# Level tables with the level innermost, and eight feed-forward layers in one stretch behind the choices

### What does this kernel compute?

```python
def balanced_assignment(scores):
    T, E = scores.shape
    C = T // E
    taken = jnp.zeros((T,), dtype=bool)
    parts = []
    for e in range(E):
        s = jnp.where(taken, -jnp.inf, scores[:, e])
        _, idx = jax.lax.top_k(s, C)
        parts.append(idx)
        taken = taken.at[idx].set(True)
    return jnp.concatenate(parts)
...
routed = feat[sort_by_expert].reshape(E, C, D)
h = layer_norm(routed, ln_g, ln_b)
h = jax.nn.gelu(jnp.einsum('ecd,edf->ecf', h, w1) + b1[:, None, :])
h = jnp.einsum('ecf,efd->ecd', h, w2) + b2[:, None, :]
out = routed + h
```

### What does the change do?

The tables get the level as their innermost dimension: VectorE still writes them level by level, into five raw buffers, and ScalarE copies each digit's table into its place in the other order. VectorE's raw tables from the second on are made ahead of the first expert's rounds one by one, and the first expert's counts wait for the copies. The feed-forward layers no longer stand between the rounds; all eight come in one stretch behind the last choice, with the lists of the last two experts inside the first two layers. GpSimd issues all eight gathers ahead of the eight scatters.

```diff
-        GROUPS = ((0, 2), (2, 4), (4, 7))
-        ladder = [flat[:, 0:(LEVELS[g[0]] + 1) * (g[1] - g[0]) * SR * NT].rearrange(
-            "p (j r e i) -> p j r e i", j=LEVELS[g[0]] + 1, r=g[1] - g[0], e=SR)
-            for g, flat in zip(GROUPS, (flat_qs, flat_ks, flat_v9))]
...
+        ladder = [carve(flat, at, STEPS[r]).rearrange("p (e i j) -> p e i j", e=SR, i=NT)
+                  for r, (flat, at) in enumerate(
+                      [(flat_qs, 0), (flat_qs, SR * NT * 32), (flat_ks, 0), (flat_ks, SR * NT * 32),
+                       (flat_v9, 0), (flat_v9, SR * NT * 16), (flat_v9, SR * NT * 32)])]
+        BUILT = ((0, 2), (2, 3), (3, 4), (4, 6), (6, 7))
+        flat_parts = parts[:].rearrange("p a b c -> p (a b c)")
+        raw = [carve(flat, at, STEPS[r0], r1 - r0).rearrange("p (j r x) -> p j r x", j=STEPS[r0], r=r1 - r0)
+               for (r0, r1), (flat, at) in zip(BUILT, (
+                   (flat_pb.bitcast(BF16), 0), (xT[:].bitcast(BF16), 0),
+                   (vb[:].rearrange("p a b h c -> p (a b h c)").bitcast(BF16), 0), (flat_parts, 0),
+                   (flat_v9, SR * NT * 48)))]
...
                 pe.wait_ge(cnt_ready[1], (RND + 1) * e + r + 1)
+                if e == 0:
+                    pe.wait_ge(ladder_ready, r + 1)
                 for i in range(NT):
                     mm = pe.matmul(reached(r), live[:, r, 1 + i:2 + i].to_broadcast([P, P]),
-                                   rungs(r, e, i), start=i == 0, stop=r == 0 and i == NT - 1)
+                                   ladder[r][:, e, i, :], start=i == 0, stop=r == 0 and i == NT - 1)
...
                     if r == 5 and e >= 1:
                         late_table(e - 1)
-                    if e >= 3:
-                        if r < 3:
-                            late_hidden(e - 3, r + 1)
-                        else:
-                            late_outputs(e - 3, r - 3)
-                    if r == 4 and e >= 2:
-                        late_rows_in(e - 2)
-                    if r == 5 and e >= 1:
+                    if r == 6 and e >= 1:
                         late_list(e - 1)
                 left_over(e)
                 tie_order(e)
-                if e >= 2:
-                    late_hidden(e - 2, 0)
...
+            def all_experts():
+
                 places(E - 2)
                 places(E - 1)
+                late_rows_in(0)
+                for n in range(E):
+                    for c in range(FC):
+                        late_hidden(n, c)
+                    if n == 0:
+                        late_table(E - 2)
+                    if n == 1:
+                        late_table(E - 1)
+                    if n < E - 1:
+                        late_rows_in(n + 1)
                     for r in range(4):
+                        late_outputs(n, r)
+                        if r == 1 and n == 0:
+                            late_list(E - 2)
+                        if r == 1 and n == 1:
+                            late_list(E - 1)
...
+            for g, (r0, r1) in enumerate(BUILT):
+                act.wait_ge(raw_ready, g + 1)
+                for r in range(r0, r1):
+                    act.copy(ladder[r].rearrange("p e i j -> p (e i) j"),
+                             raw[g][:, :, r - r0, :].rearrange("p j x -> p x j")).then_inc(ladder_ready, 1)
+            for e in range(SR - 1):
+                late_table(e)
+            all_experts()
...
+            def raw_levels(g):
+
+                r0, r1 = BUILT[g]
+                ve.memset(raw[g][:, 0], 0.0)
+                for j in range(LEVELS[r0]):
+                    ins = ve.tensor_scalar(raw[g][:, 1 + j],
+                                           digit[:, r0:r1].rearrange("p r e i -> p r (e i)"),
+                                           float(LEVELS[r0] - 1 - j), None, ALU.is_le)
+                ins.then_inc(raw_ready, 1)
...
                 for r in range(RND):
+                    if e == 0 and r < 4:
+                        raw_levels(r + 1)
                     search_round(e, r)
...
-            make_ladder(lg[:])
+            make_digits(lg[:])
+            raw_levels(0)
...
-            for e in range(E - 1):
+            for e in range(E):
                 late_gather(e)
-                if e >= 2:
-                    late_scatter(e - 2)
-            late_gather(E - 1)
-            for e in range(E - 3, E):
+            for e in range(E):
                 late_scatter(e)
```

More of the change, by code:

```diff
@@ L219, in build, with carve @@
         flat_v9 = v9_both[:].rearrange("p l i h c -> p (l i h c)").bitcast(BF16)
-        GROUPS = ((0, 2), (2, 4), (4, 7))
-        ladder = [flat[:, 0:(LEVELS[g[0]] + 1) * (g[1] - g[0]) * SR * NT].rearrange(
-            "p (j r e i) -> p j r e i", j=LEVELS[g[0]] + 1, r=g[1] - g[0], e=SR)
-            for g, flat in zip(GROUPS, (flat_qs, flat_ks, flat_v9))]
-        def rungs(r, e, i):
-            g = min(r // 2, 2)
-            return ladder[g][:, :, r - GROUPS[g][0], e, i]
+        STEPS = [n + 1 for n in LEVELS]
+        def carve(flat, at, width, n=1):
+            return flat[:, at:at + n * SR * NT * width]
+        ladder = [carve(flat, at, STEPS[r]).rearrange("p (e i j) -> p e i j", e=SR, i=NT)
[9 more added lines that the diff above has]
+                   (flat_v9, SR * NT * 48)))]
         def reached(r):
@@ L286, in build @@
         used_ready = sem("used_ready")
+        raw_ready = sem("raw_ready")
+        ladder_ready = sem("ladder_ready")
         over_ready = sem("over_ready")
@@ L853, in expert_step @@
                 tie_order(e)
-                if e >= 2:
-                    late_hidden(e - 2, 0)
-            def last_experts():
-                n = E - 4
+            def all_experts():
                 places(E - 2)
                 places(E - 1)
[L862 to L878, removed]
-                    for r in range(4):
[L880 to L884, removed]
+                late_rows_in(0)
[8 more added lines that the diff above has]
+                        late_rows_in(n + 1)
+                    for r in range(4):
+                        late_outputs(n, r)
[3 more added lines that the diff above has]
+                            late_list(E - 1)
             attention(0)
@@ L925, in _ @@
                 expert_step(e)
-            last_experts()
+            all_experts()
         @block.scalar
@@ L1083, in late_hidden, with all_experts @@
                                ).then_inc(f1["h_ready"], 1)
[L1085 to L1089, removed]
-                if e >= 2:
[L1091 to L1114, removed]
-                    for c in range(FC):
-                        late_hidden(m, c)
-                late_outputs(E - 1)
+            def all_experts():
+                late_rows_in(0)
+                for n in range(E):
+                    for c in range(FC):
+                        late_hidden(n, c)
+                    if n < 2:
+                        late_table(E - 2 + n)
+                    if n < E - 1:
+                        late_rows_in(n + 1)
+                    late_outputs(n)
             attention(0)
@@ L1149, in _ @@
             drain_x()
-            for e in range(SR):
-                expert_step(e)
-            last_experts()
+            for g, (r0, r1) in enumerate(BUILT):
[5 more added lines that the diff above has]
+                late_table(e)
+            all_experts()
         @block.vector
@@ L1423, in one_hot, with make_digits @@
                                         tokid[:].unsqueeze(1).unsqueeze(3).to_broadcast(full), ALU.mult)
-            def make_ladder(src):
+            def make_digits(src):
                 bits = src.bitcast(I32)
@@ L1440, in make_ladder @@
                 link(ins)
[L1441 to L1447, removed]
+                ve.sem_inc(cnt_ready[1], 1)
+            def raw_levels(g):
[6 more added lines that the diff above has]
+                ins.then_inc(raw_ready, 1)
             def search_round(e, r):
```

### What did one profiled run look like?

The page is one execution under the profiler, slowest core; times in us unless marked ns, Lnnn a source line. Parts: engine busy times, 40 slices in busy tenths (PEclk is TensorE's granted clock), DMA queues, the critical chain, the costliest instruction groups (busy, mean ns, idle before and its releaser), DMA issues. The chain is left out here.

```text
span 752.6 us, 14788 instructions
## 1 busy us (share of the span) xinstructions
PE 546.3 (73%) x4913; PEld 378.6 (50%) x4913; DVE 416.0 (55%) x1925; ACT 283.9 (38%) x552; POOL 162.1 (22%) x231
## 2 busy tenths in 40 slices
PE   4664998989997822496155998788872726899993
PEld 3440466667676522495022454455541425688873
DVE  3952677778861466622353776577717575444430
ACT  3653065566675300043050265466673300111132
POOL 7310002211110000378120011112112000222255
PEclk9965899899999855598586888899996655555579
DMA  8345114333310220023524023333300400011122
GB/s 232 93 118 166 33 34 136 100 99 106 107 32 0 57 60 1 22 50 35 137 70 125 7 75 114 114 99 104 100 3 0 116 0 2 16 17 16 16 28 31
DMA packets 46518, 50.30 MB, mean 67 GB/s; under 512 B 7329, under 2 KB 37858, under 8 KB 46466
## 3 DMA queue, kind: packets, MB, share of 16 engines
q1 hardware_dynamic: 37538, 35.14, 16.3%
q0 software_dynamic: 8928, 14.48, 8.9%
HBM read 35.45 MB, written 13.76 MB: 65 GB/s over the span
## 5 line engine op out<-in xcount | busy, mean ns | idle before, releaser
L580 PE MATMUL ps<-qs,ks 75*128 75x256 bf16 x512 | 104.7, 285 | 13.1 <-DMA qs<-m 12.4
L1279 DVE TENSOR_REDUCE mx<-ps 128x2 f32<-128x512 f32 x128 | 83.7, 678 | 51.3 <-PE ps L564 51.2
L564 PE MATMUL ps<-ks,qs 72*128 72x256 bf16 x512 | 103.8, 287 | 10.0 <-DMA qs<-qimg 9.2
L1274 DVE CUSTOM_DVE_ANT_0 xn<-ps,bias 128x256 f32<-128x256 f32 x256 | 95.3, 417 | 25.7 <-issue 24.6
L483 PE MATMUL ps<-bias,identb 128*128 128x512 bf16 x192 | 57.0, 434 | 63.7 <-SPq L335 24.7
L1022 ACT ACTIVATE pbuf<-ps 128x512 f32<-128x512 f32 x128 | 69.5, 597 | 38.7 <-PE ps L584 38.7
L1026 ACT ACTIVATE pbuf<-ps 128x1024 f32<-128x1024 f32 x64 | 65.6, 1028 | 33.8 <-PE ps L580 33.5
L1759 POOL TENSOR_TENSOR on<-oq,rec 128x64 f32<-128x64 f32 (+1 forms) x64 | 18.9, 295 | 266.4 <-DVE rec L1310 266.4
L600 PE MATMUL ps<-pbuf,vb 128*32 128x256 f32 x1024 | 75.0, 414 | 0.7
L564 PEld LDWEIGHTS ps<-ks,qs 72*128 72x128 bf16 x512 | 43.5, 101 | 53.6 <-issue 17.1
L580 PEld LDWEIGHTS ps<-qs,ks 75*128 75x128 bf16 x512 | 51.2, 102 | 28.7 <-DMA qs<-m 13.8
(11 more groups left out here) (282 smaller groups left out, 1029.5 us busy)
## 6 DMA issues: line engine op xcount, KB each, us to landing
ks<-kimg SPq DMA_DIRECT2D x96, 96.0 KB
qs<-qimg SPq DMA_DIRECT2D x32, 288.0 KB
w<-in_L_ffn_w POOLq DMA_DIRECT2D x32, 256.0 KB, 5.2
kimg<-parts SPq DMA_DIRECT2D x16, 192.0 KB, 2.7
qimg<-parts SPq DMA_DIRECT2D x16, 192.0 KB, 5.4
xaug<-xn SPq DMA_DIRECT2D x2, 1088.0 KB, 6.3
qs<-m SPq DMA_DIRECT2D x96, 4.0 KB, 1.8
on<-in_ctx SPq DMA_DIRECT2D x2, 512.0 KB, 5.5
```

The costliest lines, as they stand in the source:

```text
L564: mm = pe.matmul(o, qs[0:PAIRS, slot // 2, c0 + st * P:c0 + st * P + P], ks[0:PAIRS, slot // 2, c0:c0 + S], start=True, stop=True)
L580: mm = pe.matmul(o, ks[0:ROWS, slot // 2, h * S + tt * P:h * S + tt * P + P], qs[0:ROWS, slot // 2, h * S:h * S + S], start=True, stop=l == 1)
L1274: ins = ve.tensor_tensor_reduce(flat_xn[:, (h % 2 * 2 + st) * S:(h % 2 * 2 + st + 1) * S], ps[:, h % 2, st * S:st * S + S], bias[:, st, :] ...
L1279: ins = ve.tensor_reduce(mx[:, w % 2, 2 * h:2 * h + 2], ps[:, h % 2, :].rearrange("p (a b) -> p a b", a=2), AX.X, ALU.max)
```

### How long did it take before?

| what | value |
|---|---|
| median of three runs | 751.49 us |
| profiled execution, its time | 754.31 us |
| its span | 752.6 us |
| TensorE busy | 546.3 us (73%) |
| VectorE busy | 416.0 us (55%) |
| ScalarE busy | 283.9 us (38%) |
| GpSimd busy | 162.1 us (22%) |
| granted TensorE clock, 600 to 720 us of the span | 0.50 |
| granted TensorE clock, 730 to 740 us | 1.00 |

### What did the forecast say?

VectorE and TensorE taking turns bound it up to the end of the choices, GpSimd's gathers and scatters the tail. Second expert at 630, six choices 65.5, choices end about 697, plus 49: 746, so 747 us; 8 in 10 between 736 and 764.

### Did it help?

Slower: a run takes 0.85% more time than it did.

The changed kernel is slower: 758.5 us median of 42 runs against 752.6 us of 42 runs of the kernel before, ratio 1.0085 with a 95% interval of 1.0066 to 1.0105, so 5 to 8 us. Executions fall into a faster and a slower state, and the ratios here compare runs of the faster one alone, so they are not quite the quotients of the medians. The two profiled executions differ by only 0.8 us in span (753.4 and 752.6), because in the profile of the changed kernel everything ahead of the last layer's tables was 5.9 us shorter: the first write of a table came at 597.93 us, against 603.82 before. The change is not behind that, as far as the profiles show: in two of the experiments' kernels, which write the new tables too, the first write came at 603.16 and 602.98.

What follows compares the result with a forecast made beforehand.

Steps and rivals of the forecast that it cites:

- a small loss in building the tables: Tables and first expert: with the copies, the second expert starts at 630 against 626.79, a loss of 3 us.
- a gain in the choices: Six choices after the first: 10.9 us an expert, 65.5 in all, ending at about 697 against 720.03, 23 us gained.
- most of that gain given back in the tail: From the last choice to the end: 49 us, from 697 to 746, gives most of the choices' 23 us back.
- the size of the reordering copies: Seven ScalarE copies after the first table build: about 1 ns an element, 3.6 and 1.8 us each, 20 in all.
- strongest danger: Copies on the first expert's path: strided reads slow them to double, 20 us more, about 766 us; no separate chance given.
- The counts: Rounds of the choices: a dense wide count at 0.7 us against 1.09, a narrow one 0.2 cheaper; 2.1 us an expert.
- The tail: After the last choice: two layers about 12 us, gather pair 2.6, sixteen scatters 30, closing 4.8; layers keep pace.
- The other danger: Feed-forward layers staying at half clock would do as much as slowed copies, about 766 us; no separate chance given.

### Why was the prediction wrong?

The prediction was 747 us, a small gain, and the median came out at 758.5: inside the stated range of 736 to 764, but a loss. Its account has three parts: a small loss in building the tables, a gain in the choices, and most of that gain given back in the tail. Two of the three held.

The step that failed is the size of the reordering copies. The prediction priced them at about 1 ns an element, 20 us in all, from a ScalarE instruction that read 1024 packed f32 elements where TensorE leaves its results, and so put the second expert's start 3 us later than before. They took 35.3 us, 6.2 to 6.8 us for 3584 elements, and the second expert started 19 us later, counted from the start of the tables. That is the main cause of the measured outcome against the forecast: from the start of the tables to the end, 142 us were forecast (603.97 to 746) and 155.3 passed, and of these 13.3 us the second expert's start makes up 15.9, the other six choices -2.9 and the tail 0.3. At the forecast price of the copies the same kernel would have taken about 743 us, a gain; this is an estimate, 758.5 less 15.3, for no run shortened them. The reason for their price is the read side: the copy turns a table written level by level into one with the level innermost, so each element lies 224 or 448 bytes from the one read before it. An extra copy of the same 3584 bf16 elements, packed on both sides, took 3.17 us, and the one that read 224 bytes apart took 6.81. That the copies are on the path in full was shown by making them longer: with the steps moved from the read side to the write side they took 49.6 us more, and the stage of the tables and the first expert grew by 49.6 us too. The Trainium skill's page "Advanced Engine Details and Errata", section "Memory Cachelines", says that at least two accesses have to fall into one 16-byte line of SBUF, the memory that the tables lie in, for full performance; extra copies read with a step of 16 bytes (448 elements in 0.98 us) and of 8 bytes (896 in 0.99) agree with it. The prediction did name reads apart as its strongest danger, on the ground that TensorE paid for them too, and priced it at 20 us more; it was 15 more. So it had the mechanism, but as a rival: the sum took the packed price without a reason why these reads should be free.

The counts were right in direction and a little better than forecast. A wide count of sixteen products was put at 0.7 us with packed levels and took 0.61, against 1.09 before; six choices were put at 65.5 us and took about 64, against 93 before. Part of the nearness is luck: a wide count gave back 0.47 us where 0.39 was forecast, a narrow one 0.11 (0.70 to 0.59) where 0.2 was. The forecast's own steps add up to 695.5 for the end of the choices (630 and 65.5), and it went on with about 697.

The tail was right, term by term: 49 us were forecast from the last choice to the end, and 49.3 passed (12.5 to the last gathers where 12 were forecast, 2.5 for the gather pair where 2.6 were, 29.4 for the scatters where 30 were, and 4.8 behind them). It was put down to GpSimd, whose one gather pair and sixteen scatters do run without a break from 716.65 to 748.56 of the profile. But the eight layers are nearly as late: their results come 4.4 us apart (712.2 to 743.3 us, seven steps), and the last, with its two scatters and the closing 4.8 us, would give 752.2 us even with an idle GpSimd, against 753.4; this is an estimate from those rows. The other danger that the prediction named, layers that stay at half clock, did not come: the granted clock was 1.00 from 710 to 740 us.

What the forecast did not look at is whether the stretch has anything to gain once the tables are packed. It has little, and that is the second cause of the loss beside the copies. With the layers put back between the rounds and the new tables kept, the kernel took 745.9 us, ratio 0.989 to the kernel before, while the whole change has 1.0085. Before, a layer between the rounds was dear: an expert with one took 16.6 us at a granted clock of 0.50, and moving all layers out, with the old tables, took 15.9 us from the choices and added 16.9 to the tail, ratio 0.9986. With packed tables the mixed stretch ran at a granted clock of 1.00 and an expert took 10.8 us with a layer and 10.6 without, so the move saves 2.8 us of all the choices and still adds 16.0 to the tail. Of the 5.8 us that a mixed expert became shorter, I put 2.2 down to the shorter counts and 3.6 to the clock, an estimate; why the clock rose is open. The sum of the change in the two profiles is +19.0 for tables and first expert, -29.0 for the other six, and +16.7 for the tail: +6.7 us, beside 6.4 by the ratio of the timed runs. The packed tables by themselves are a gain in spite of their dear copies (6.5 us by the profiles); the stretch turns it into a loss.

### What carries over to other kernels?

Price a reordering copy by the step of its reads and writes, from a row or a probe with the same step, and not from a packed row of the same engine; and ask whether it lies on the path, as here, where the first seven rounds each waited for one. When a change has two halves, ask of each what it is worth beside the other: work that is worth moving out of a stage while the stage is slow may be nearly free there once the stage has been mended.

### What did the runs show of the hardware?

- ScalarE's copy of 3584 bf16 elements took 3.17 us packed, 6.2 us read 448 bytes apart, 6.8 us read 224 bytes apart, and 15.8 us written 64 bytes apart. That writes apart cost 2.3 times what reads apart do was not expected; nor that the copies with the longer step were the cheaper ones, in two copies against two and in the narrow ones too (3.20 against 3.50). These copies read other buffers as well, so it is not shown that the step is the reason.
- The packed pace is 3172/3584 = 0.89 ns an element, the fixed part included. The Trainium skill's page "ScalarE: Activation LUTs", section "What ACT_TABLE_LOAD costs", gives 186 ns and 0.833 ns an element for an ACTIVATE with immediate scale and bias. By the Trainium skill's figures 3584 elements would take 3171 ns, an estimate, and the trace agrees: the packed copy took 3172.
- A mixed stretch of rounds and layers in which TensorE is busy in 10.00 of 10 us stayed at a granted clock of 0.50 in the kernel before, and one in which it is busy in 9.8 ran at 1.00 with the packed tables. What of the counts made the difference (their reads, or the time between them) was not taken apart; there is one profile of each kernel. A pair of a layer's products took 1.15 us at 0.50 and 0.63 at 1.00.
